# A fifth row set of eight by mask product instead of a gather, in the typed edge passes of a graph network

## The diff under test

In the typed passes superchunk 5 of each chunk joins superchunks 0, 2, 4 and 6: its last gather is replaced by a product. The fifth mask is the one that the weighted pass makes for its own superchunk 5, and that pass now stores it in DRAM. The typed passes hold three mask tiles instead of two, and the rules that say when a tile, a PSUM bank or a stored mask is free are written by tables of who used it last. `SINGLE_BACK` is False, so the bank of the turned-back sums stays as it was, and the hunks that only name it are left out.

```diff
@@ -78,11 +78,13 @@
 SEC = 8
 TILE_AT = 3
 TILE_LOADS = 8 + 4
-BY_PRODUCT = {1: (0, 2, 4, 6), 2: (0, 1, 2, 4, 5, 6), 3: (0, 2, 4, 6), 4: (0, 2, 4, 6)}
-STORED = (0, 2, 4, 6)
-MASK_TILES = {1: 2, 2: 3, 3: 2, 4: 2}
+BY_PRODUCT = {1: (0, 2, 4, 6), 2: (0, 1, 2, 4, 5, 6), 3: (0, 2, 4, 5, 6), 4: (0, 2, 4, 5, 6)}
+TILES = {1: (0, 1, 0, 1), 2: (0, 1, 2, 0, 1, 2), 3: (0, 1, 2, 0, 1), 4: (0, 1, 2, 0, 1)}
+BANKS = {1: ((7, 0), (7, 0), (7, 0), (7, 0)), 2: ((6, 0), (7, 0), (6, 0), (7, 0), (6, 0), (7, 0)),
+         3: ((6, 0), (7, 0), (6, 0), (7, 0), (6, 0)), 4: ((6, 0), (7, 0), (6, 0), (7, 0), (6, 0))}
 LOAD_AHEAD = {2: 4, 3: 7, 4: 7}
 TYPED = (3, 4)
+SINGLE_BACK = False
 MASK_AHEAD = {1: 3, 2: 3, 3: 6, 4: 6}
 TYPE_AHEAD = 2
 PICK_AHEAD = {1: 1, 2: 1, 3: 3, 4: 3}
@@ -109,7 +111,7 @@
     ctab = nc.dram_tensor("chunk_table", [NC, NF * CH], f32).ap()
     keep_d = nc.dram_tensor("step_keeps", [NGRP, P], bf16).ap()
     group_d = nc.dram_tensor("node_group_rows", [NS, P], f16).ap()
-    masks_d = nc.dram_tensor("node_masks", [NI * len(STORED), P, JA * P], bf16).ap()
+    masks_d = nc.dram_tensor("node_masks", [NI * K, P, JA * P], bf16).ap()
     edge_counts = nc.dram_tensor("boundary_counts", [ST * SEC * T, 1], f32).ap()
     sums_d = nc.dram_tensor("slot_sums", [NPAD + SLOTS, AW], f32).ap()
 
@@ -166,10 +168,11 @@
         masks = big[:, x3w:x3w + 3 * JA * P // 2].bitcast(bf16).rearrange("p (b a e) -> p b a e", b=3, a=JA)
         after = big[:, 2 * J * D:]
         x3p_typed = shared[:, 0:x3w].bitcast(bf16).rearrange("p (n a d b) -> p n a d b", n=3, a=JA, b=JB)
-        masks_typed = after[:, 0:JA * P].bitcast(bf16).rearrange("p (b a e) -> p b a e", b=2, a=JA)
-        chosen = after[:, JA * P:JA * P + T * D]
-        x_row, x_col = (after[:, JA * P + T * D + n * P:JA * P + T * D + n * P + P] for n in range(2))
-        typ_n = after[:, JA * P + T * D + 2 * P:JA * P + T * D + 2 * P + NS]
+        tw = 3 * JA * P // 2
+        masks_typed = after[:, 0:tw].bitcast(bf16).rearrange("p (b a e) -> p b a e", b=3, a=JA)
+        chosen = after[:, tw:tw + T * D]
+        x_row, x_col = (after[:, tw + T * D + n * P:tw + T * D + n * P + P] for n in range(2))
+        typ_n = after[:, tw + T * D + 2 * P:tw + T * D + 2 * P + NS]
         x3 = big[:, 0:x3w].bitcast(bf16).rearrange("p (j n) -> p j n", j=J)
         aw = (J + T) * P // 2
 
@@ -336,7 +339,7 @@
         s_grl = [sem(f"node_group_rows_loaded{h}") for h in range(2)]
         s_x3p = sem("table_rows_split")
         s_msk = sem("node_groups_masked")
-        s_mst = [sem(f"masks_stored{b}") for b in range(2)]
+        s_mst = {q: [sem(f"masks_stored{q}{b}") for b in range(3)] for q in (1, 2)}
         s_mld = [sem(f"masks_loaded{b}") for b in range(3)]
         s_pgt = sem("rows_multiplied")
         s_chosen = sem("nodes_of_groups_chosen")
@@ -541,39 +544,43 @@
             done = NI * sum(len(BY_PRODUCT[o]) for o in range(1, q))
             return done + c * len(BY_PRODUCT[q]) + sum(m < n for m in BY_PRODUCT[q])
 
-        def half(q, n):
-
-            return BY_PRODUCT[q].index(n) % 2
+        def last_user(q, c, n, homes):
+
+            i, count = BY_PRODUCT[q].index(n), len(BY_PRODUCT[q])
+            before = [m for m in range(i) if homes[q][m] == homes[q][i]]
+            if before:
+                return products_until(q, c, 0) + before[-1] + 1
+            return products_until(q, c, 0) - count + max(m for m in range(count) if homes[q][m] == homes[q][i]) + 1
 
         def tile_of(q, n):
 
-            return BY_PRODUCT[q].index(n) % MASK_TILES[q]
-
-        def tile_free(q, c, n):
-
-            return products_until(q, c, n) - MASK_TILES[q] + 1
+            return TILES[q][BY_PRODUCT[q].index(n)]
+
+        def stored(q):
+
+            return [n for n in made(q) if any(n in BY_PRODUCT[o] for o in range(q + 1, NPASS))]
 
         def made(q):
 
-            return [n for n in BY_PRODUCT[q] if q == MLP or n not in STORED]
+            return [n for n in BY_PRODUCT[q] if not any(n in BY_PRODUCT[o] for o in range(1, q))]
 
         def made_until(q, c, n):
 
             return NI * sum(len(made(o)) for o in range(1, q)) + c * len(made(q)) + sum(m < n for m in made(q))
 
-        def in_tile(q, b, until=K):
-
-            return sum(tile_of(q, m) == b and m < until for m in STORED)
-
-        def stored_until(c, n):
-
-            b = tile_of(MLP, n)
-            return 16 * (c * in_tile(MLP, b) + in_tile(MLP, b, n))
+        def stored_until(q, c, n, b):
+
+            rows = [m for m in stored(q) if tile_of(q, m) == b]
+            return 16 * (c * len(rows) + sum(m < n for m in rows))
+
+        def loads(q, b, until=K):
+
+            return sum(tile_of(q, m) == b and m < until for m in BY_PRODUCT[q] if m not in made(q))
 
         def loaded(q, c, n):
 
             b = tile_of(q, n)
-            return 16 * (NI * sum(in_tile(o, b) for o in range(MLP + 1, q)) + c * in_tile(q, b) + in_tile(q, b, n + 1))
+            return 16 * (NI * sum(loads(o, b) for o in range(MLP + 1, q)) + c * loads(q, b) + loads(q, b, n + 1))
 
         def typed_until(q, c, n):
 
@@ -586,11 +593,18 @@
 
         def product_bank(q, n):
 
-            return bank(7 if q == MLP else 6 + half(q, n), JB * D)
-
-        def picked_until(q, c, n):
-
-            return products_until(q, c, n) - (q != MLP)
+            b, at = BANKS[q][BY_PRODUCT[q].index(n)]
+            return bank(b)[:, at:at + JB * D]
+
+        def back_bank(q, k):
+
+            return bank(2 if q == MLP and SINGLE_BACK else 2 + k % 2)
+
+        def all_stored(eng, q):
+
+            for b in range(3):
+                if stored(q):
+                    since(eng, s_mst[q][b], stored_until(q, NI, 0, b))
 
         def product_loads(q):
 
@@ -700,21 +714,23 @@
                 rows = group_d[bass.ds(c * K + h * KD, KD), :].rearrange("k e -> (k e)")[None, :].to_broadcast([P, KD * P])
                 sp.dma_start(grows[:, KD * h:KD * h + KD, :].rearrange("p k e -> p (k e)"), rows).then_inc(s_grl[h], 16)
 
-            def store_mask(s, c, n):
-
-                if n in STORED:
-                    sp.wait_ge(s_msk, made_until(MLP, c, n + 1))
-                    sp.dma_start(masks_d[bass.ds(c * len(STORED) + STORED.index(n), 1), :, :].rearrange("m p e -> p (m e)"),
-                                 masks[:, tile_of(MLP, n), :, :].rearrange("p a e -> p (a e)")).then_inc(s_mst[tile_of(MLP, n)], 16)
+            def store_mask(q, s, c, n):
+
+                if n in stored(q):
+                    sp.wait_ge(s_msk, made_until(q, c, n + 1))
+                    sp.dma_start(masks_d[bass.ds(c * K + n, 1), :, :].rearrange("m p e -> p (m e)"),
+                                 masks[:, tile_of(q, n), :, :].rearrange("p a e -> p (a e)")).then_inc(s_mst[q][tile_of(q, n)], 16)
 
             def load_mask(q, s, c, n):
 
-                if n in STORED:
-                    since(sp, s_pgt, tile_free(q, c, n))
+                if n in BY_PRODUCT[q] and n not in made(q):
+                    b = tile_of(q, n)
+                    since(sp, s_pgt, last_user(q, c, n, TILES))
+                    if q == MLP + 1:
+                        since(sp, s_mst[q][b], stored_until(q, c, n, b))
                     to = masks_typed if q in TYPED else masks
-                    sp.dma_start(to[:, tile_of(q, n), :, :].rearrange("p a e -> p (a e)"),
-                                 masks_d[bass.ds(c * len(STORED) + STORED.index(n), 1), :, :].rearrange("m p e -> p (m e)")
-                                 ).then_inc(s_mld[tile_of(q, n)], 16)
+                    sp.dma_start(to[:, b, :, :].rearrange("p a e -> p (a e)"),
+                                 masks_d[bass.ds(c * K + n, 1), :, :].rearrange("m p e -> p (m e)")).then_inc(s_mld[b], 16)
 
             def edge_pass(q):
                 if made(q):
@@ -734,11 +750,11 @@
                     sp.dma_start(edge_counts.rearrange("(a t) n -> a (t n)", t=T), slr[0:ST * SEC, 1, 0:T]).then_inc(s_bwr, 16)
                     sp.wait_ge(s_bwr, 16)
                     sp.dma_start(bnd_v[:, :], edge_counts).then_inc(s_bld, 16)
+                if stored(q):
                     for s in range(2):
-                        store_mask(s, 0, s)
-                else:
-                    for b in range(2):
-                        sp.wait_ge(s_mst[b], stored_until(NI, STORED[b]))
+                        store_mask(q, s, 0, s)
+                if q != MLP:
+                    all_stored(sp, q - 1)
                     sp.wait_ge(s_x3p, q)
                     for s in range(LOAD_AHEAD[q]):
                         load_mask(q, s, 0, s)
@@ -760,11 +776,13 @@
                     if made(q) and n % KD == KD - 1 and (not isinstance(c, int) or c + 1 < NI):
                         since(sp, s_msk, made_until(q, c, n + 1))
                         load_groups(c + 1, n // KD)
-                    s1, c1, n1, there = place(s, c, n, 2 if q == MLP else LOAD_AHEAD[q])
-                    if there and q == MLP:
```

(30 more changed lines are left out.)

## What the kernel has to compute

```python
def _rgcn_conv(x, src, dst, edge_type, inv_deg, basis, comp, root, bias):
    xs = x[src]
    c = comp[edge_type]
    m = c[:, 0:1] * (xs @ basis[0])
    for b in range(1, basis.shape[0]):
        m = m + c[:, b:b + 1] * (xs @ basis[b])
    agg = segment_sum(m * inv_deg[:, None], dst, num_segments=n_nodes)
    return agg + x @ root + bias
...
x = x + _L1_gnn_ref(h, edge_index, ...)      # pass 1, "MLP": maximum of an MLP of each edge
x = x + _L2_gnn_ref(h, edge_weight, ...)     # pass 2, weighted: mean of weighted rows
x = x + _L3_gnn_ref(h, edge_index, edge_type_8, ...)   # passes 3 and 4, typed
```

## The kernel as it stood

| | before |
|---|---|
| median of 3 runs | 8494.15 us (8487.0 to 8499.41) |
| the profiled execution's own time / its span | 8496.42 / 8494.0 us |
| TensorE busy | 6670.2 us (79%) |
| VectorE busy | 5291.6 us (62%) |
| GpSimd busy | 5785.0 us (68%) |
| ScalarE busy | 1854.0 us (22%) |
| mean granted TensorE clock | 0.913 of full speed |
| gathers in the typed passes | 2738, 2658.6 us busy, 893.8 us idle before them |
| HBM traffic | 966.07 MB, 114 GB/s |

### Its profile

How to read it: one execution, slowest core, us unless ns; L and a number is a source line. 1 busy time by engine, 2 the same in 40 slices (tenths; PEclk the granted TensorE clock), 3 DMA queues, 4 the chain that set the end, 5 groups by cost and what they waited for, 6 DMA issues and landing times. The chain is left out here.

```text
span 8494.0 us, 167853 instructions
## 1 busy us (share of the span) xinstructions
PE 6670.2 (79%) x47814; PEld 4768.9 (56%) x47814; DVE 5291.6 (62%) x9996; ACT 1854.0 (22%) x4749; POOL 5785.0 (68%) x5797
## 2 busy tenths in 40 slices
PE   3788867787778739888888688888887788888884
PEld 3677745555555526666666455555554455555553
DVE  9999976666666655555555465555555555555554
ACT  0577723333333300000000211111111211111110
POOL 2222267777777767777777677777777777777777
PEclk7899979999999969999999899898988889999987
DMA  5400035555555524444444343343333443333333
GB/s 187 167 16 16 14 95 151 150 154 151 152 153 149 145 62 125 126 121 120 121 120 122 110 116 108 107 108 108 108 108 99 130 107 107 108 107 107 107 107 80
DMA packets 780743, 966.07 MB, mean 114 GB/s; under 512 B 353587, under 2 KB 391347, under 8 KB 777780
## 3 DMA queue, kind: packets, MB, share of 16 engines
q1 hardware_dynamic: 480870, 558.48, 21.6%
q0 software_dynamic: 185600, 197.76, 12.9%
q10 hardware_dynamic: 114198, 208.88, 6.5%
HBM read 595.28 MB, written 369.25 MB: 114 GB/s over the span
## 5 line engine op out<-in xcount | busy, mean ns | idle before, releaser
L893 POOL DMA_INDIRECT gat<-typed_table,idx x2738 | 2658.6, 971 | 893.8 <-issue 729.0
L893 POOL DMA_INDIRECT gat<-node_table,idx x2640 | 2606.5, 987 | 840.5 <-issue 753.4
L1937 PE MATMUL ps<-big 128*128 128x320 bf16 x14700 | 2279.8, 307 | 168.5 <-DVE big L1402 116.4
L1937 PE MATMUL ps<-shared,big 128*128 128x320 bf16 x11760 | 1897.5, 325 | 54.9 <-DMA big<-node_masks 54.9
L1937 PEld LDWEIGHTS ps<-big 128*128 128x128 bf16 x14700 | 1459.2, 101 | 767.0 <-DVE big L1402 146.3
L1937 PEld LDWEIGHTS ps<-shared,big 128*128 128x128 bf16 x11760 | 1247.9, 106 | 623.8 <-issue 55.2
L2001 PE MATMUL ps<-ident,gat 128*128 128x128 f32 x3136 | 644.4, 289 | 972.2 <-DVE gat L1503 719.4
L991 ACT COPY dmp<-ps 128x256 f32<-128x256 f32 x1568 | 579.8, 370 | 2939.3 <-PE ps L1955 2920.6
L2001 PEld LDWEIGHTS ps<-ident,gat 128*128 128x128 f32 x3136 | 385.3, 145 | 1337.6 <-issue 1318.9
L1498 DVE COPY idx<-srct_i 128x4 int32 (+1 forms) x784 | 148.6, 190 | 1291.5 <-DMA gat<-typed_table,idx 1276.3
L1415 DVE SCALAR_TENSOR_TENSOR picked_nodes<-node_ids,nodes_in_groups,ps 128x320 f32<-128x320 f32 x882 | 478.4, 542 | 693.6 <-PE ps L1937 427.9
(11 more groups left out here) (314 smaller groups left out, 7300.3 us busy)
## 6 DMA issues: line engine op xcount, KB each, us to landing
scan_rows<-dmp ACTq DMA_DIRECT2D x784, 256.0 KB
big<-node_masks SPq DMA_DIRECT2D x588, 320.0 KB
flags<-keep_and_type_rows SPq DMA_DIRECT2D x784, 128.0 KB
node_masks<-big SPq DMA_DIRECT2D x196, 320.0 KB
spread_table<-tsl SPq DMA_DIRECT2D x101, 576.0 KB
shared<-spread_table SPq DMA_DIRECT2D x196, 288.0 KB
gat<-typed_table,idx POOLq DMA_INDIRECT x2738
gat<-node_table,idx POOLq DMA_INDIRECT x2640
```

Source lines behind the costliest of these rows:

```text
L893: nc.gpsimd.indirect_dma_start(gat[:, k, g // ST, g % ST, :], None, table[:, :], bass.IndirectOffsetOnAxis(ap=idx[:, k, g:g + 1], axis=0)) ...
L1937: last = nc.tensor.matmul(product_bank(q, n), by[:, tile_of(q, n), a, :], rows[:, t, a, :, :].rearrange("p d b -> p (d b)"), start=a == 0 ...
```

## On the chip

Faster: a run takes 1.4% less time than it did.

The kernel after takes 8382.1 us (8372.12 to 8388.27, 4 runs) against 8494.5 us before: 112.4 us less, a ratio of 0.9864 (0.9848 to 0.988). Nearly all of it lies in the two typed passes (the profiled spans differ by 112.8 us, 8494.0 against 8381.2 us). From the first typed gather to the last it was 4822.2 to 8409.9 us before, 3587.7 us, and is now 4820.9 to 8297.7 us, 3476.8 us: 110.9 us less. Their columns are the length of the stretch, busy time (and instructions) of PE, PEld, DVE, ACT and POOL, then the granted clock, the DMA share and GB/s.

What follows compares the result with a forecast made beforehand. GpSimd's gathers were taken to bound the typed passes: 98 gathers x 1.24 us = 122 us removed, of which about 1.06 us a chunk kept, 104 us, giving 8390 us from 8494.5 us; range 8355 to 8465 us.

Steps and rivals of the forecast that it cites:

- What bounds the stage: Typed passes: GpSimd bounds the kernel, issuing gathers back to back at 1.24 us each, 1.30 us with all idle time.
- What goes: Typed passes: one gather of 28 leaves each of the 2 x 49 chunks, 98 x 1.24 = 122 us.
- What the product costs in the end: Typed chunks: of the 1.24 us gather removed, about 1.06 us is kept; the product costs the other 0.18 us.
- The sum: Whole kernel: 98 chunks x 1.06 us kept = 104 us gained, giving 8390 us.
- TensorE's load: Typed chunk: 30.2 us busy becomes 36 us at clock 0.90 or about 33 at full, against 33.5 us of gathers.
- The clock rises as TensorE's pauses shrink: Typed passes: from clock 0.90 towards full as pauses shrink; products of 5.80 us after a pause become rare.
- The other side: Typed passes: clock stays 0.90, a chunk's first product waits for the previous pick; pitch 1.5 us longer, 8640 us; slower 0.08.
- The 49 extra stores of the weighted pass hide: Weighted pass: the 49 added mask stores hide, adding no time.

## Review

### Why the prediction was right

The main cause is the one forecast: GpSimd issues gathers back to back through both typed passes and sets their pace, and the change takes one gather of 28 from each of 98 chunks. With only that gather left out, and no product in its place, the kernel took 8379.7 us; with gather and product exchanged, as the change does, 8382.1 us; with the product made and the gather kept, 8503.1 us. The kernel before took 8494.5 us, and 8490.9 us (median of 13 runs) beside these variants.

- *What bounds the stage*, a gather every 1.24 to 1.30 us: right. In 1200 us of the last typed pass GpSimd issued 952 gathers before, 949 after, 950 with the gather alone left out, 950 with the product alone added and 952 with 26 gathers a chunk: 1.26 us each, with TensorE's clock at 0.90 or 1.00, TensorE 82% to 94% busy, and 107 to 125 GB/s moved. The Trainium skill, in "DMA: Bandwidth & Descriptors", section "Anatomy of one DMA — SWDGE (gpsimd) path", counts the making of descriptors as a small part of one transfer's time. No run here shows how much of a gather's instruction that is. What the runs show is that, where thousands of gathers follow one another, the whole instruction sets the pace, with a median of 952 ns and 0.30 us to the next. Leaving a gather out takes away its transfer too; that the transfers are not the limit is argued, not tested, from the queue that carries them, whose packets took 12.9% of the 16 DMA engines' span before.
- *What goes*, 98 gathers, 122 us: right in kind. Leaving the gather out alone took away 111.1 us (8379.7 against 8490.9 us; by the interval 99 to 127 us). Between the first and the last typed gather it took away 117.5 us, and the change 110.9 us. What is missing from 122 us is no larger than the spread of repeated runs (8372 to 8388 us for the kernel after), so one trace cannot say where it went.
- *What the product costs in the end*, forecast without a working as 0.18 us of a chunk's 1.24 us, 18 us in all: too much by these medians. With the gather left out in both, the product made the kernel 2.4 us slower (8382.1 against 8379.7 us), which is within the noise; with the gather kept in both, 12.3 us (8503.1 against 8490.9 us; by the interval 2 to 18 us). That is 0.02 to 0.13 us a chunk for 4.25 us of matmuls.
- *The sum*, 104 us and 8390 us, against 112.4 us and 8382.1 us measured: closer than its two terms. By the medians the gather gave 11 us less than forecast and the product cost 16 us less, so the errors partly cancel, and that part is luck.
- *TensorE's load*, forecast as about 33 us a chunk at the full clock against 33.5 us of gathers, so nearly level: the size was 2 us too high, and TensorE had more room than forecast. TensorE was busy 1088.24 us for 949 / 27 = 35.1 chunks, 31.0 us a chunk against a pitch of 34.1 us. The forecast took its 30.2 us a chunk before the change from a stretch that also held the making of the typed table; the inner stretch before shows 982.74 / 34 = 28.9 us. With that figure the same working, 6.0 us more and the clock up from 0.90, gives 31.4 us, so this was most of the miss. The forecast also put a product before the change at 4.89 us, counting 183 products; the group's 5550 matmuls are 185 products, 4.84 us each. With a second gather of each chunk left out of the kernel after, TensorE was 94% busy, and the time fell by another 121.7 us.
- *The clock rises as TensorE's pauses shrink*: right, 0.90 to 1.00 in the stretch read, and the average product went from 4.85 to 4.25 us. So the added product and its types product, 5.4 us of matmuls a chunk at the full clock, cost only 2.1 us of busy time. The Trainium skill, in "TensorE: Matmul & The Clock Gate", section "What's actually happening", has a throttled default that activity lifts, with the engine at one of two levels, 1.2 or 2.4 GHz; the trace agrees: before the change, with TensorE waiting 196.3 of 1200 us for gathered rows, a part of the time was granted at the lower level, and after it, with 9.9 us of that wait left, the mean was 1.00. The sum of the pauses is not what orders the kernels: with a bank of its own for the fifth product TensorE was idle 87.5 of 1200 us at a clock of 0.98, and in the kernel after 111.8 us at 1.00. And the clock gave none of the gain: 8379.7 us at 0.90, 8503.1 us at 1.00.
- *The other side*, the first product of a chunk waiting for VectorE's pick (of the node within its group) that frees the PSUM bank it shares with the last product of the chunk before, so that TensorE sets the pace at 8640 us: the wait came, but not its price. In 35.1 chunks TensorE waited 29.9 us in that place, 0.9 us a chunk, and 50.1 us in one that the forecast did not name, the fifth product of a chunk waiting for the pick of the third, which uses the same bank. Both together, 2.3 us a chunk, cost nothing that shows in the time: with a bank of its own for the fifth product, which removes both waits, the kernel took 8384.8 us, and TensorE waited 59.9 us for gathered rows instead.
- *The 49 extra stores of the weighted pass hide*: right. Its last gather started at 4708.5 us of the span, 4710.3 us before, at 132 instead of 122 GB/s.

### What to carry to other kernels

Find the engine whose instructions follow one another without a wait, count them, and price the change by those: here 8494.5 us less 1.26 us for each gather left out came within 0.2% of every measured time (at most 14 us, where one gather a chunk is worth 123 us), whatever the other engines did. Here the work put on TensorE, which waits for that pace, came mostly out of its waits and hardly out of the time (2 to 12 us for 98 products), and it stayed so up to 94% busy. A new wait on such an engine, or a larger share of the chain of waits, was then no sign that it set the end. Take such sums from the inside of a stage, without the work at its edges.

### Not expected of the hardware

The pace of GpSimd's gathers did not move with the traffic: 949 to 952 in 1200 us from 107 to 125 GB/s, and with VectorE busy from 684 to 840 us of the 1200. The clock's rise had been forecast; its size is worth keeping: 30 more matmuls a chunk on TensorE, and the other products and the transposes of gathered rows became faster. At a clock of 0.90 a product took 4.85 us on average (659.8 us for 136 products in this stretch), at 1.00 4.25 us; a transpose of gathered rows went from 294 to 274 ns, while the matmul by the type matrices stayed at 638 and 641 ns.
